# The causal mask of an attention block: added by TensorE in the score bank, or by VectorE together with the row extreme

### What does this kernel compute?

```python
def _L0_attn_ref(x, e, p, ln_w, W_qk, W_o, wte):
    H = 12
    xn = _layernorm(x, ln_w)
    avg_wte = jnp.mean(wte, axis=0)
    Q = xn[:, None, :, :] * W_qk[None, :, None, :]
    attn = jnp.einsum('bhse,bhte->bhst', Q, Q) / math.sqrt(eb)
    causal = jnp.tril(jnp.ones((sb, sb), dtype=bool))
    attn = jnp.where(causal[None, None], attn, -jnp.inf)
    attn = jax.nn.softmax(attn, axis=-1)
    Vv = xn[:, None, :, :] - avg_wte[None, None, None, :]
    out = jnp.einsum('bhst,bhte->bhse', attn, Vv)
    N_reg = 1.0 / jnp.arange(1, sb + 1, dtype=jnp.float32)
    out = out * N_reg[None, None, :, None]
    out = out.transpose(0, 2, 1, 3).reshape(xb, sb, H * eb)
    out = out @ W_o.T
    return out
```

### What does the change do?

The mask is no longer added to the scores by a matmul with the identity. The factor on wqk has its sign turned, so that the bank holds negated scores, and the mask holds +1e30 above the diagonal. VectorE runs one tensor_tensor_reduce for each head, 12 an image instead of 3 reduces: it adds the mask, writes the sum back to the bank, and takes the row minimum, which is the negated row maximum. ScalarE's exponential reads the bank with scale -1.

```diff
-        maskr = sb("maskr", [L, L], F32R)
...
             def row_max(k, q, j):
 
                 dve.wait_ge(s_ready, 3 * k + j + 1)
-                nc.vector.tensor_reduce(nmax[:, q, HG * j:HG * j + HG], s_ps[:, j, :].rearrange("p (h l) -> p h l", l=L),
-                                        AX.X, ALU.max, negate=True).then_inc(nmax_ready, 1)
+                for i in range(HG):
+                    head = s_ps[:, j, L * i:L * i + L]
+                    ins = nc.vector.tensor_tensor_reduce(head, head, mask[:], 1.0, 3e38, ALU.add, ALU.min,
+                                                         nmax[:, q, HG * j + i:HG * j + i + 1])
+                ins.then_inc(nmax_ready, 1)
...
-            nc.vector.tensor_copy(maskr[:], mask[:]).then_inc(maskr_ready, 1)
...
-            nc.vector.tensor_scalar(wqk[:], wqk[:], float(D) ** -0.5, None, ALU.mult).then_inc(wqk_sq, 1)
+            nc.vector.tensor_scalar(wqk[:], wqk[:], -float(D) ** -0.5, None, ALU.mult).then_inc(wqk_sq, 1)
...
                     ins = nc.scalar.activation(probs[:, q, i, :], s_ps[:, j, L * (i % HG):L * (i % HG) + L],
-                                               ACT.Exp, bias=nmax[:, q, i:i + 1], accum_out=rsum[:, q, i:i + 1])
+                                               ACT.Exp, bias=nmax[:, q, i:i + 1], scale=-1.0,
+                                               accum_out=rsum[:, q, i:i + 1])
...
             def scores(k, q):
-                if k == 0:
-                    pe.wait_ge(maskr_ready, 1)
                 pe.wait_ge(ys0_ready, k + 1)
                 pe.wait_ge(ys1_ready, k + 1)
                 for j in range(3):
                     if k > 0:
                         pe.wait_ge(exp_ready, 3 * k - 2 + j)
-                    nc.tensor.matmul(s_ps[:, j, :], identr[:], maskr[:, None, :].to_broadcast([L, HG, L]),
-                                     start=True, stop=False)
                     for c in range(2):
                         ins = nc.tensor.matmul(s_ps[:, j, :], xt[q][:, c, :],
                                                ys[:, c, HG * j:HG * j + HG, :].rearrange("p h l -> p (h l)"),
-                                               start=False, stop=(c == 1))
+                                               start=(c == 0), stop=(c == 1))
                     ins.then_inc(s_ready, 1)
...
-        "mask": np.triu(np.full((L, L), -1e30, np.float32), 1),
+        "mask": np.triu(np.full((L, L), 1e30, np.float32), 1),
```

More of the change, by code:

```diff
@@ L159, in mixing_phase @@
         s_ready = sem("s_ready")
-        maskr_ready = sem("maskr_ready")
         nmax_ready = sem("nmax_ready")
```

### What does the profiler show before the change?

How to read it: one execution, slowest core, us unless ns; L and a number is a source line. 1 busy time by engine, 2 the same in 40 slices (tenths; PEclk the granted TensorE clock), 3 DMA queues, 4 the chain that set the end, 5 groups by cost and what they waited for, 6 DMA issues and landing times. The chain is left out here.

```text
span 1193.9 us, 21904 instructions
## 1 busy us (share of the span) xinstructions
PE 1111.1 (93%) x7640; PEld 939.6 (79%) x7640; DVE 900.9 (75%) x1680; ACT 675.1 (57%) x2368; POOL 472.5 (40%) x332
## 2 busy tenths in 40 slices
PE   2799999999999999999958999979999999969998
PEld 1477787787787777778648999878888888859998
DVE  6877878878878788776888995156788887648884
ACT  1465465455455455546525665145788888846664
POOL 2645655655555554354343221003444444411110
PEclk9899999999999999999988997796999999979999
DMA  8854355355345441000008000001000000000001
GB/s 208 210 103 91 72 103 99 69 99 105 70 90 107 79 81 27 1 1 1 1 4 210 10 0 0 1 5 61 1 0 0 0 0 0 1 1 21 26 26 33
DMA packets 26180, 60.21 MB, mean 50 GB/s; under 512 B 4307, under 2 KB 17350, under 8 KB 25734
## 3 DMA queue, kind: packets, MB, share of 16 engines
q0 software_dynamic: 7056, 38.54, 16.9%
q1 hardware_dynamic: 19062, 20.86, 6.9%
HBM read 55.94 MB, written 3.15 MB: 49 GB/s over the span
## 5 line engine op out<-in xcount | busy, mean ns | idle before, releaser
L498 ACT ACTIVATE probs<-s_ps,nmax 128x128 f32<-128x128 f32 x384 | 134.4, 372 | 141.1 <-DVE nmax L356 141.1
L598 PE MATMUL s_ps<-ys,xt 96*128 96x512 f32 x384 | 183.3, 599 | 0.0
L619 PE MATMUL ring<-w,xs 128*128 128x512 f32 (+1 forms) x640 | 164.9, 380 | 1.5 <-ACT probs_t L492 1.5
L1477 ACT ACTIVATE probs_a<-s_ps_a,nmax_a 128x128 f32<-128x128 f32 x384 | 136.0, 392 | 50.5 <-DVE nmax_a L1406 50.4
L1358 POOL TENSOR_TENSOR probs_a<-probs_a,rinv_a 128x768 f32<-128x768 f32 x64 | 94.0, 1469 | 127.1 <-DVE rinv_a L1418 127.1
L619 PEld LDWEIGHTS ring<-w,xs 128*128 128x128 f32 x640 | 115.7, 192 | 25.3 <-ACT probs_t L492 1.7
L245 POOL TENSOR_TENSOR rstd<-mv,nhalf 128x1 f32<-128x1 f32 x32 | 61.1, 1909 | 184.7 <-DVE mv L314 184.7
L1097 ACT ACTIVATE gf_f<-hid_ps_f,b 128x256 f32<-128x256 f32 x192 | 79.4, 464 | 92.8 <-PE hid_ps_f L1176 89.7
L625 PE MATMUL o_ps<-g,probs_t 128*128 128x192 f32 x768 | 130.2, 326 | 1.0 <-ACT probs_t L492 1.0
L598 PEld LDWEIGHTS s_ps<-ys,xt 96*128 96x128 f32 x384 | 73.9, 192 | 67.1 <-issue 63.0
L1174 PE MATMUL hid_ps_f<-xs_f,w 128*128 128x256 f32 x768 | 121.1, 290 | 5.4 <-DVE xs_f L942 5.4
(11 more groups left out here) (187 smaller groups left out, 2435.8 us busy)
## 6 DMA issues: line engine op xcount, KB each, us to landing
wte_acc<-in_wte POOLq DMA_DIRECT2D x49, 768.0 KB, 9.7
cls_a<-in_a SPq DMA_DIRECT2D x10, 576.0 KB, 12.0
out<-h SPq DMA_DIRECT2D x16, 192.0 KB, 2.0
x_pad<-in_x SPq DMA_DIRECT2D x2, 1152.0 KB, 26.4
raw<-in_ffn_w SPq DMA_DIRECT2D x4, 384.0 KB, 7.0
g<-in_w_o SPq DMA_DIRECT2D x1, 1152.0 KB, 9.4
g<-in_w_o SPq DMA_DIRECT2D x2, 576.0 KB, 12.9
probs<-in_w_o SPq DMA_DIRECT2D x1, 1152.0 KB, 18.4
```

The source lines that it names most:

```text
L498: ins = nc.scalar.activation(probs[:, q, i, :], s_ps[:, j, L * (i % HG):L * (i % HG) + L], ACT.Exp, bias=nmax[:, q, i:i + 1], accum_out=rs ...
L598: ins = nc.tensor.matmul(s_ps[:, j, :], xt[q][:, c, :], ys[:, c, HG * j:HG * j + HG, :].rearrange("p h l -> p (h l)"), start=False, stop=( ...
L619: nc.tensor.matmul(ring[b][:, 0:hi - lo], stack[i], w5[:, i, lo:hi], start=(i == 0), stop=False)
L1477: ins = nc.scalar.activation(probs[:, q, GR * p + g, :], s_ps[:, p, L * g:L * g + L], ACT.Exp, bias=nmax[:, q, p, g:g + 1], accum_out=rsum ...
```

### What were the times without the change?

| what | value |
|---|---|
| time, median of 3 | 1191.52 us (1190.88 to 1193.19) |
| profiled execution, its own time | 1195.88 us |
| its span in the trace | 1193.9 us |
| TensorE busy, matmul | 1111.1 us, 93% |
| VectorE busy | 900.9 us, 75% |
| ScalarE busy | 675.1 us, 57% |
| GpSimd busy | 472.5 us, 40% |
| 320 to 400 us: TensorE, VectorE, ScalarE, GpSimd busy | 80.00, 64.41, 42.73, 43.76 us |
| granted TensorE clock in that stretch | 1.00 |

### What did the forecast say?

Two loops, TensorE's and one through VectorE and ScalarE, were taken to bound the mixing phase. Growth of 1.1 us in 26 convolving steps, 28.6 us, with the last six roughly cancelled, led to 1220 us, range 1200 to 1237.

### Faster or slower?

Slower: a run takes 1.7% more time than it did.

The changed kernel took 1212.63 us (median of 4, 1210.86 to 1213.13) against 1191.2 us for the kernel before in the same comparison: ratio 1.0174, 95% interval 1.0156 to 1.0192. Timed once more on another chip it took 1211.68 us against 1193.12 us, ratio 1.0151 (1.013 to 1.0171). It is slower by 19 to 21 us in these medians. The profiled executions differ by 16.0 us in span, 1209.9 against 1193.9 us.

A forecast was written before the change was run, and what follows sets the result against it.

The forecast's parts named there:

- two loops of nearly the same length: Mixing phase: TensorE's work and a VectorE-ScalarE loop, some 17.6 us an image, both set the pace; only shortening both would help.
- What the mask matmul is worth: TensorE, mixing phase: three mask matmuls at 0.22 us, 0.65 us an image, 21 us in all; removal only makes TensorE wait more.
- What the new operation costs: VectorE, row extreme: each per-head operation estimated at 0.30 us, between 0.17 by columns and 0.34 for the exponential's spacing.
- not 0.62: VectorE, first group: row extreme takes about 1.3 instead of 0.68 us, 0.62 more before the exponentials.
- not 0.48: VectorE, second group: needs 1.86 us where ScalarE's first four exponentials cover 1.38, another 0.48 us.
- the forecast's own sum: Mixing phase: both groups' delays lengthen the loop by 1.1 us in 26 convolving steps, 28.6 us in all.
- "same": Whole kernel: the outcome of an unchanged time, given chance 0.05, beside faster 0.07 and slower 0.88.
- Where the third group lies: VectorE, third group: its row extreme lies in the 1.50 us of slack before the copy of xs.
- the missing tap roughly cancels the loss: Last six images of the mixing phase: without a convolution tap, the 1.1 us growth is roughly cancelled.
- The strongest way to the other side: Mixing phase: operations cost only their columns, TensorE is the true bound, 0.65 us over some 30 images comes off, 1172 us.

### Why was the prediction right, and where its sizes were off?

The main cause of the measured outcome: with the per-head operations on VectorE, 1.12 us pass instead of 0.71 from the start of the first group's row extreme (the row maximum, here the minimum of negated scores) to ScalarE's first exponential, and the second four exponentials are held up by another 0.26. Both lie on a loop that sets the pace of every image that convolves: row extreme of the first group of four heads, exponentials of two groups, copy of the transposed probabilities that frees a PSUM bank, transposes of the next image into that bank, VectorE's copy of them (xs), layer norms of the image after it, next row extreme. The step went from 17.66 to 18.29 us in each image that still convolves. Moving each row extreme in the changed kernel ahead of the convolution tap (one VectorE operation of a later image) that stood before it, no work changed, brought the step to 17.63 us and the time to 1194.76 us, level with the kernel before (ratio 0.9988, interval 0.9974 to 1.0003).

Which engine sets the step. It was forecast that two loops of nearly the same length do, TensorE's own order and the one above, and that only shortening both would help. Right. Without the mask matmuls and with nothing in their place the kernel took 1193.24 us against 1194.87, and its step stayed at 17.66 us; with only the row maximum moved ahead of the tap the kernel before took 1189.34 against 1193.12, and its step went to 17.59. Neither half brings its full 0.6 us a step. Both loops were shorter in the late images of the kernel without mask matmuls, which no longer convolve, and there the step was 16.97 instead of 17.59 us. The Trainium skill, page "Perfetto Trace Analysis", section "Identifying the Most-Contended Engine", says to optimise first the engine with the highest occupancy, and to judge TensorE not by its matmul busy share but by its weight loads or its rate of arithmetic. The trace agrees with the warning: matmuls were busy 80.00 of 80 us, and taking work from them alone gave nothing in a step with convolution. By weight loads TensorE stood at 60.58 us and VectorE at 64.41, so that rule would have pointed to VectorE; but a shorter loop through VectorE alone brought 0.07 us a step, since TensorE's order stood right behind it.

What the mask matmul is worth. It was priced at 0.22 us a matmul, 0.65 us an image, and taking it away was said to lengthen TensorE's wait and nothing else. Right: with the mask matmuls put back into the changed kernel, TensorE's wait before the transposes went from 1.17 to 0.49 us and the kernel took 1210.35 us, no more than the changed kernel's 1212.63. The price came from a group's 1.95 us divided by nine passes; the rows show five matmuls a group and no passes, but the 0.68 us of wait and the 0.62 us a late step bear the 0.65 out. Only in the late images did leaving them out of the kernel before show, by 0.62 us a step.

What the new operation costs. This is the term that was mis-sized: 0.30 us a head was estimated, between 0.17 by columns and 0.34 for an exponential with its accumulator read; it took 0.25. So the first group cost 0.41 us more and not 0.62, the second 0.26 and not 0.48, 0.63 a step and not 1.1. With 0.25 the forecast's own sum gives 0.42 and 0.28, 18 us over 26 steps in place of 28.6; 26 times the measured 0.63 is 16.4, and the trace has 15.3 up to the feed-forward phase. The timed medians are 19 to 21 us apart, so that 1220 missed 1212.63 by only 7 us is in part luck: against the traced difference the sum was too high by 13 us. At 1.7% the slowdown is clear of the noise (interval 1.0156 to 1.0192) but under 2%; if "same" means within 2%, its chance of 0.05 was set too low, again by the price of one operation. The Trainium skill, page "VectorE: DVE Perf Modes", section "Two Vector instructions with no wait between them", states that an operation that also writes out its accumulator is two instructions; the trace agrees, with 384 reads of some 0.134 us beside 384 operations. They cost little here, because the next operation starts in the same moment as the read ahead of it (316.07 us for both).

Where the third group lies. Its longer row extreme was placed in VectorE's 1.50 us wait before the copy of xs. Right: with the new operation in the third group alone (the other two masked by TensorE) the wait fell to 1.10 us, the usual step stayed at 17.66 us, and the kernel took 1192.68 us against 1194.87.

The late images. It was said that in the last six, which no longer convolve, the missing tap roughly cancels the loss. They came out slightly faster, 17.37 against 17.59 us a step: without the tap the loop above is 0.66 us shorter and the second group's four operations, 1.0 us, fit under ScalarE's first four exponentials at 1.38, so that 18.29 - 0.66 - 0.26 = 17.37 us is left of it, while TensorE's order no longer holds it up. TensorE still waits 0.29 us before its transposes there, where it was busy without a gap before. Over the last five copies the gain is 0.5 us, since the very last step, 17.38 against 17.05 us, lost 0.33 of it.

The strongest way to the other side, 1172 us with TensorE as the true bound, would have needed steps of about 17.0 us. As a repeated step these appeared only where the mask matmuls were gone, the reduces were still there, and the convolution was over. So the size forecast erred on the slow side by the price of one operation: 0.05 us, for four heads in each of two groups, in 26 images, is 10.4 us.

### What carries over to other kernels?

An engine that is busy all the time can have a second loop of the same length beside it, through other engines and back over a freed buffer. Before moving work off it, compare the two loops: here they were 17.66 and 17.59 us long, and the 0.65 us taken off the engine were worth nothing while the other loop held. Price the added work by what waits for it, not by the engine's busy share: the same 0.40 us cost nothing in the third group, and in the first group it lengthened every step. And look at where the work stands: with the row extremes ahead of the taps, the same work cost 17.63 us a step against 17.59 for the kernel before in that order.

### What did the runs show of the hardware?

An operation on 128 columns with an accumulator result, one input in PSUM and the output back to PSUM, ran every 0.25 us on VectorE (0.28 to 0.33 us in its row), and four of them took 0.96 us until the next operation started, against 0.60 us for one reduce of 512 columns: splitting the reduce into four raised it by 60% only, mask and write included. The accumulator read of 0.13 us starts together with the next operation and hides behind it, except for the last of a group, which ScalarE waits for. On ScalarE an exponential with its read is spaced 0.34 us, so it was a poor stand-in for VectorE's price.

A VectorE operation on 192 columns with two operands in SBUF took 2.45 or 2.93 us where a 2.75 us GpSimd operation on SBUF had started just before it, and ended 0.22 us after that; with GpSimd idle, in the first images, it took 0.42 or 0.40 us.

The steps repeat to 0.01 or 0.02 us, but the traces of most kernels have one to three steps that are 0.2 to 1.8 us longer, at varying places. Single executions of the kernel before spread over 5 to 7 us in one comparison. Part of that lies in the phases behind the mixing: the same instructions took 567.0 us at a mean granted clock of 0.93 and 559.5 us at 0.95 in two traces.
